# Positions added by VectorE where embedding rows leave PSUM, and row fetches in the first two groups of a pair

### What does this kernel compute?

```python
def _forward(x, emb, pos, Wq, bq, Wk, bk, Wv, bv, Wo, bo, W1, b1, W2, b2):   # x: 32 x 256 token ids
    h = emb[x] + pos[:s][None]                 # emb 8000 x 128, pos rows 0..255
    def layer(h, p):                           # 8 heads of 64, 4 layers, causal softmax attention
        o = attention(h, p)
        h = h + (o @ wo + bo_)
        ff = jax.nn.relu(h @ w1 + b1_) @ w2 + b2_
        return h + ff
    ...
# then a recurrent block (normalised input, conv, linear scan, gelu gate), added to h,
# then a mixture of 8 experts (top 2) on the normalised h, added to h
```

### Which lines change?

The positions are kept turned (`posT`) from the first stage on, in place of `pos_rows`. GpSimd no longer adds positions to the fetched rows; TensorE turns the rows as fetched, and DVE adds `posT` where it takes the turned block out of PSUM to `hT` (before, ScalarE copied it). DVE waits for ScalarE's copy from the same bank ahead of that. TensorE waits for the fetch itself, where it had waited for the addition. GpSimd issues the fetches of rows 0 and 1 at the end of group 0 and of rows 2 and 3 at the end of group 1 (before: groups 1 and 2), each behind the turning of the row that it overwrites. ScalarE's wait ahead of splitting the new rows now looks at DVE's count.

```diff
@@ -71,7 +71,7 @@
-def embed_stage(nc, hT, ident, ids, emb, pos, index, pos_rows, pairs, beside=None):
+def embed_stage(nc, hT, ident, ids, emb, pos, index, posT, pairs, beside=None):
     vocab = emb.shape[0]
     n_tiles = ids.shape[0] * ids.shape[1] // P
...
@@ -83,7 +83,7 @@
         wrap = pool.sbuf("wrap", [n_tiles, P])
         index_now = [pool.sbuf(f"index_now{t}", [P, 1], U32) for t in range(RING)]
         rows = [pool.sbuf(f"rows{t}", [P, P]) for t in range(RING)]
-        posT = pool.sbuf("posT", [P, SEQ])
+        pos_rows = pool.sbuf("pos_rows", [P, 2, P])
         turned = [pool.bank(f"turned{t}") for t in range(RING)]
         setup_ps = pool.bank("setup_ps")
         pos_ps = pool.bank("pos_ps")
...
@@ -212,7 +212,7 @@
         self.load(sp, 0)
-def layers_stage(nc, hT, ident, weights, emb, index, pos_rows, embedded):
+def layers_stage(nc, hT, ident, weights, emb, index, posT, embedded):
...
@@ -319,7 +319,6 @@
         index_copied = pool.sem("index_copied")
         gathered = [pool.sem(f"gathered{t}") for t in range(4)]
-        rows_ready = pool.sem("rows_ready")
         zeroed = pool.sem("zeroed")
         bias_turned = pool.sem("bias_turned")
         setup_done = pool.sem("setup_done")
...
@@ -415,14 +414,8 @@
                                       bass.IndirectOffsetOnAxis(ap=index_now[t][:, 0:1], axis=0))\
                   .then_inc(gathered[t], DMA)
-            def add_position(g, t):
-                gp.wait_ge(gathered[t], (g + (1 - embedded)) * DMA)
-                gp.tensor_tensor(rows[t][:, :], rows[t][:, :], pos_rows[:, t % 2, :], ALU.add).then_inc(rows_ready, 1)
-
             for t in range(4):
                 gather(embedded, t)
-            for t in range(4):
-                add_position(embedded, t)
             def hidden_lo_of(g, n):
                 gp.wait_ge(hidden_hi_made, g * FS + (n + 1))
...
@@ -446,11 +439,8 @@
                     if has_prev and j >= 2:
                         for n in (2 * j - 4, 2 * j - 3):
                             hidden_lo_of(g - 1, n)
-                    if gathers and j >= 2:
-                        for t in (2 * j - 4, 2 * j - 3):
-                            add_position(g + 3, t)
-                    if gathers and 1 <= j < 3:
-                        for t in (2 * j - 2, 2 * j - 1):
+                    if gathers and j < 2:
+                        for t in (2 * j, 2 * j + 1):
                             gp.wait_ge(turned, (g * UNITS + t) * 2 + 1)
                             gather(g + 3, t)
...
@@ -511,7 +501,7 @@
                 first_ps, second_ps = unit_ps[k % 2]
                 if embed:
-                    pe.wait_ge(rows_ready, g * 4 + (k + 1))
+                    pe.wait_ge(gathered[k], g * DMA + DMA)
                 pe.wait_ge(normed, unit * 4 + 2)
                 if embed:
                     pe.transpose(second_ps[:, SEQ:SEQ + P], rows[k][:, :], ident[:, :])
...
@@ -703,9 +693,14 @@
                 dve.wait_ge(exped, unit * 4 + 4)
                 dve.reciprocal(inverse[k % 2][:, :], sums[k % 2][:, :]).then_inc(inverted, 1)
-            def take_turned(g, k):
+            def take_turned(g, k, embed=False):
                 unit = g * UNITS + k
                 dve.wait_ge(turned, unit * 2 + 2)
+                if embed:
+                    dve.wait_ge(turned_out[1], unit + 1)
+                    half = k % 2 * P
+                    dve.tensor_tensor(columns(hT, g * PAIR + (2 * PAIR + k * P), P), unit_ps[k % 2][1][:, SEQ:SEQ + P],
+                                      posT[:, half:half + P], ALU.add)
                 dve.tensor_copy(probsT[k % 2][:, 0:4 * P], unit_ps[k % 2][0][:, :]).then_inc(turned_out[0], 1)
             def take_heads(g, j):
...
@@ -837,7 +832,7 @@
                     at = take(GROUPS[j][0], at)
                     if j == 0 and place == "second":
                         change_1(layer, last_read=(piece_base(g - 1), pieces_by_place(True, True).index(("f", 3))))
-                    take_turned(g, 2 * j)
+                    take_turned(g, 2 * j, embed and j < 2)
                     at = take(GROUPS[j][1], at)
                     if j == 1 and has_prev:
                         split_c(g - 1)
...
@@ -847,7 +842,7 @@
                     if j == 3 and place == "second":
                         dve.wait_ge(h2_made, g + (PAIRS - 1))
                         change_2(layer)
-                    take_turned(g, 2 * j + 1)
+                    take_turned(g, 2 * j + 1, embed and j < 2)
                     at = take(GROUPS[j][3], at)
                     if j == 0 and place == "last":
                         change_qk(layer + 1, last_read=(base, OWN.index(("q", 3))))
...
@@ -890,11 +885,9 @@
                     act.activation(own, own, ACT.Exp, bias=least[k % 2][:, q:q + 1], scale=-1.0,
                                    accum_out=sums[k % 2][:, q:q + 1]).then_inc(exped, 1)
-            def take_turned(g, k, embed=False):
+            def take_turned(g, k):
                 unit = g * UNITS + k
                 act.wait_ge(turned, unit * 2 + 1)
-                if embed:
-                    act.activation(columns(hT, g * PAIR + (2 * PAIR + k * P), P), unit_ps[k % 2][1][:, SEQ:SEQ + P], ACT.Copy)
                 act.activation(probsT[k % 2][:, 4 * P:6 * P], unit_ps[k % 2][1][:, 0:2 * P], ACT.Copy)\
                    .then_inc(turned_out[1], 1)
...
@@ -943,20 +936,20 @@
                     if j == 1 and has_prev:
                         split_c(g - 1)
                     if j == 2 and embed:
-                        act.wait_ge(turned_out[1], g * UNITS + 4)
+                        act.wait_ge(turned_out[0], g * UNITS + 4)
                     if j == 2 and has_next:
                         split_h(g + 2, parity)
                     at = take(GROUPS[j][0], at)
-                    take_turned(g, 2 * j, embed and j < 2)
+                    take_turned(g, 2 * j)
                     at = take(GROUPS[j][1], at)
                     if j == 3 and place == "second":
                         act.wait_ge(fed, g - 1)
                         make_hi("2", hi_2)
                     if GROUPS[j][2][0] != "f":
                         at = take(GROUPS[j][2], at)
-                        take_turned(g, 2 * j + 1, embed and j < 2)
+                        take_turned(g, 2 * j + 1)
                     else:
-                        take_turned(g, 2 * j + 1, embed and j < 2)
+                        take_turned(g, 2 * j + 1)
                         at = take(GROUPS[j][2], at)
                     at = take(GROUPS[j][3], at)
                     if j == 1 and place == "first":
...
@@ -1936,10 +1929,10 @@
         with ExitStack() as early:
             first = Pools(nc, early, "first")
             index = first.sbuf("index", [P, tokens // P], U32)
-            pos_rows = first.sbuf("pos_rows", [P, 2, P])
+            posT = first.sbuf("posT", [P, SEQ])
             weights = LayerWeights(first, (Wq, bq, Wk, bk, Wv, bv, Wo, bo, W1, b1, W2, b2))
-            embed_stage(nc, hT, ident, x, emb, pos, index, pos_rows, 2, beside=weights.load_first)
-            layers_stage(nc, hT, ident, weights, emb, index, pos_rows, 2)
+            embed_stage(nc, hT, ident, x, emb, pos, index, posT, 2, beside=weights.load_first)
+            layers_stage(nc, hT, ident, weights, emb, index, posT, 2)
         X = whole.sbuf("X", [P, tokens])
         with ExitStack() as middle:
             weights = RecurrentWeights(Pools(nc, middle, "recw"),
```

### What does the profiler show before the change?

How to read it: one execution, slowest core, us unless ns; L and a number is a source line. 1 busy time by engine, 2 the same in 40 slices (tenths; PEclk the granted TensorE clock), 3 DMA queues, 4 the chain that set the end, 5 groups by cost and what they waited for, 6 DMA issues and landing times. The chain is left out here.

```text
span 3166.9 us, 62620 instructions
## 1 busy us (share of the span) xinstructions
PE 2971.2 (94%) x19816; PEld 2281.9 (72%) x19816; DVE 2200.7 (69%) x7381; ACT 2016.4 (64%) x6255; POOL 1716.5 (54%) x2842
## 2 busy tenths in 40 slices
PE   6899999999999999999999999999988578799999
PEld 4677777777777777777777777777764224699998
DVE  4677777788887788888877887888765565433333
ACT  3666666777777777777777777777755332344444
POOL 5777777766666676666666666666662230000000
PEclk9999999999999999999999999999999799899999
DMA  2000000000000000000000000000000000000000
GB/s 56 8 8 8 8 8 8 2 1 21 2 1 1 1 1 1 21 2 2 1 1 1 1 1 1 2 1 1 1 3 2 0 0 27 4 11 10 10 10 10
DMA packets 23116, 20.78 MB, mean 7 GB/s; under 512 B 3768, under 2 KB 19760, under 8 KB 22832
## 3 DMA queue, kind: packets, MB, share of 16 engines
q1 hardware_dynamic: 20784, 13.10, 1.4%
q0 software_dynamic: 2048, 4.20, 0.9%
HBM read 13.09 MB, written 4.19 MB: 5 GB/s over the span
## 5 line engine op out<-in xcount | busy, mean ns | idle before, releaser
L439 POOL TENSOR_SCALAR lay_probs<-lay_probs,lay_inverse 128x256 f32<-128x256 f32 (+1 forms) x2048 | 887.0, 452 | 658.7 <-DVE lay_inverse L704 642.8
L890 ACT ACTIVATE lay_probs<-lay_probs,lay_least 128x256 f32<-128x256 f32 (+1 forms) x2048 | 903.3, 442 | 445.3 <-DVE lay_least L695 445.3
L695 DVE CUSTOM_DVE_ANT_0 lay_probs<-lay_ps_unit,lay_mask 128x256 f32<-128x256 f32 (+1 forms) x2048 | 589.6, 353 | 62.9 <-PE lay_ps_unit L502 62.4
L709 DVE COPY lay_probsT<-lay_ps_unit 128x512 f32<-128x512 f32 x512 | 351.2, 686 | 180.1 <-PE lay_ps_unit L527 178.6
L502 PEld LDWEIGHTS lay_ps_unit<-lay_K,lay_Q 64*128 64x128 f32 x4096 | 333.6, 187 | 124.9 <-issue 92.1
L502 PE MATMUL lay_ps_unit<-lay_K,lay_Q 64*128 64x256 f32 (+1 forms) x4096 | 406.8, 338 | 8.2 <-DVE lay_probsT L709 8.2
L890 ACT ACTIVATION_READ_ACCUMULATOR lay_probs<-lay_probs,lay_least 128x1 f32 x2048 | 382.6, 187 | 0.0
L429 POOL TENSOR_TENSOR lay_hidden_lo<-lay_hidden,lay_hidden_hi 128x512 fp32r<-128x512 f32 x256 | 323.6, 1283 | 17.7 <-ACT lay_hidden_hi L883 17.7
L1898 DVE SCALAR_TENSOR_TENSOR exp_total<-exp_ps_y,exp_route_now,exp_total 128x128 f32<-128x128 f32 x512 | 144.2, 344 | 271.9 <-PE exp_ps_y L1814 271.9
L1861 ACT ACTIVATE exp_hidden<-exp_ps_hidden,exp_b_col 128x512 f32<-128x512 f32 x256 | 175.9, 687 | 244.0 <-PE exp_ps_hidden L1804 244.0
L405 POOL TENSOR_TENSOR lay_O_lo<-lay_O,lay_O_hi 128x512 fp32r<-128x512 f32 x256 | 329.2, 1286 | 0.7 <-ACT lay_O_hi L912 0.7
(11 more groups left out here) (289 smaller groups left out, 6538.0 us busy)
## 6 DMA issues: line engine op xcount, KB each, us to landing
out<-exp_total SPq DMA_DIRECT2D x16, 256.0 KB, 2.3
first_raw<-in_L_tok_W SPq DMA_DIRECT2D x8, 256.0 KB, 5.1
first_raw_q<-in_L_tok_Wq SPq DMA_DIRECT2D x4, 256.0 KB, 2.6
first_raw_k<-in_L_tok_Wk SPq DMA_DIRECT2D x4, 256.0 KB, 2.9
first_raw_v<-in_L_tok_Wv SPq DMA_DIRECT2D x4, 256.0 KB, 3.8
first_raw_o<-in_L_tok_Wo SPq DMA_DIRECT2D x4, 256.0 KB, 4.6
all_expert_w<-in_L_ffn_w SPq DMA_DIRECT2D x1, 1024.0 KB, 5.3
all_expert_w<-in_L_ffn_w SPq DMA_DIRECT2D x8, 128.0 KB, 4.7
```

What stands on the lines that cost most here:

```text
L439: gp.tensor_scalar(probs[k % 2][:, a:b], probs[k % 2][:, a:b], inverse[k % 2][:, q:q + 1], 1.0, ALU.mult, ALU.mult)\
L695: dve.tensor_tensor_reduce(out=probs[k % 2][:, a:b], in0=unit_ps[k % 2][h][:, own:own + width], in1=mask[:, 2 * P - width:2 * P], scale=SC ...
L709: dve.tensor_copy(probsT[k % 2][:, 0:4 * P], unit_ps[k % 2][0][:, :]).then_inc(turned_out[0], 1)
L890: act.activation(own, own, ACT.Exp, bias=least[k % 2][:, q:q + 1], scale=-1.0, accum_out=sums[k % 2][:, q:q + 1]).then_inc(exped, 1)
```

### How long did it take before?

| | before |
|---|---|
| median of three runs | 3168.95 us (3167.53 to 3169.7) |
| profiled execution | 3168.74 us, span 3166.9 us |
| TensorE matmul busy | 2971.2 us (94%) |
| VectorE (DVE) busy | 2200.7 us (69%) |
| ScalarE (ACT) busy | 2016.4 us (64%) |
| GpSimd (POOL) busy | 1716.5 us (54%) |

### Did it help?

Run time went down by 1.8%.

| | before | after |
|---|---|---|
| median | 3169.32 us (3167.53 to 3172.02, 4 runs) | 3112.33 us (3110.78 to 3112.37, 4 runs) |
| ratio, 95% interval | | 0.9818 [0.9801, 0.9835] |
| span of the profiled execution | 3166.9 us | 3110.6 us |
| TensorE busy | 2971.2 us | 2952.4 us |

The kernel became 57 us (1.8%) faster. The two spans differ by 56.3 us. Of these, 18.8 us are TensorE's busy time (2971.2 - 2952.4): the same 19816 matmuls ran quicker. The other 37.5 us are idle time of TensorE. The matmuls come in the same order in both, so stretches can be compared by count. The stretch with the fetching pairs, from the 401st to the 3501st matmul, took 493.8 us before and 439.2 us after: 54.6 us less, 16.8 us of them busy time.

What follows compares the result with a forecast made beforehand. The prediction took TensorE to bound the layer stage. It expected 43 us saved in the fetching pairs, less 7 us charged for additions on DVE: 36 us less, so 3133 us, range 3112 to 3156.

Steps and rivals of the forecast that it cites:

- TensorE bounds the stage: Layer stage: TensorE is busy nearly all the time, except in the thirteen pairs that also fetch embedding rows.
- the fourth group was 4.8 us too long: Fetching pairs: the fourth of four groups took 13.67 us against 8.87 us for the first, some 62 us over thirteen.
- the fetches fit into the idle time of the first group: GpSimd, first group: idle 4.25 us before the next normalisation, just the room of two fetches of about 2 us each.
- the waits for probabilities nearly vanish: TensorE in fetching pairs: waits for GpSimd's normalised probabilities, 29.7 us in 13 waits, should nearly vanish.
- main term: Fetching pairs: vanishing waits for probabilities and the slow matmuls behind them save about 3.3 us a pair, 43 us in all.
- 29.7 us of waiting over its thirteen pairs: TensorE waiting for GpSimd's normalised probabilities in the fetching pairs, read as 29.7 us in 13 waits.
- some of the late copies of the third group: DVE, third group: some late copies were expected to stay after the change; no size given.
- slow matmuls behind the gap: TensorE: matmuls run slower after a wait for probabilities; their saving is counted within the 3.3 us a pair.
- The charge of 7 us for DVE's additions: DVE: added PSUM additions and waits for ScalarE's copy mostly hide; second group's scores may start 0.3 to 0.6 us late.
- The way to end slower: First group's fetches only shift the wait into the second; 28 late DVE copies cost 14 us: 3183 us; slower 0.06.

### Why was the prediction right in direction and too small?

**The main cause** is the place of the two fetches in GpSimd's queue. With the fetches alone moved to the first two groups the kernel took 0.983 and, in a second run, 0.9872 of the time before; with the additions alone moved to DVE 0.9942; with both 0.9818. With all of the change but the fetches in the third and fourth groups it took 1.0022. A fetch costs GpSimd about 2.0 us (0.19 of index copy, 0.78 of waiting for it, 0.97 to 1.05 of issue), and in the third group two of them stood ahead of a normalisation that TensorE needed next. In the first group GpSimd had waited 4.25 us for DVE anyway; after the change 0.35 us of it are left. The stretch with the fetching pairs, counted between the same two matmuls (the 401st and the 3501st) in every trace, shows it without the rest of the kernel: 493.8 us before, 439.2 us after, 441.4 and 453.7 us with the fetches alone moved, 479.9 us with the additions alone, 505.5 us with the additions on DVE and the fetches in the third and fourth groups.

**Right:** TensorE bounds the stage; the fourth group was 4.8 us too long; the fetches fit into the idle time of the first group; the waits for probabilities nearly vanish (from 29.7 us to 1.6 us between 150 and 760 us).

**The step that failed** is the size of the main term: "about 3.3 us a pair, 43 us in all", less 7 us for DVE's additions, where the kernel became 57 us faster. It measured 4.7 us a pair: a pair took 40.24 us before (the mean of eight, from the wait that ends at 152.21 us to the one at 474.13 us) and 35.54 us after. Over the whole stretch of the fetching pairs it came to 54.6 us. The other 1.7 us between the spans lie outside it (the first 400 matmuls took 2.5 us longer after, the last 3816 took 3.5 us less) and belong to no step: in a second execution of the changed kernel those last matmuls took 778.9 us, against 774.3 us in the first and 777.8 us before. The prediction had read the whole excess of a slow group, 4.8 us, and then took less, for three reasons:

- Its 29.7 us of waiting over its thirteen pairs are 2.3 us each. That window starts at 150 us and misses the first of the pairs, and there were 12 and not thirteen with such a wait: the first has no work of a previous pair in its groups. The 12 waits make 32.5 us, 2.7 us each: 3.06 us in an ordinary pair, 0.87 to 2.47 us in the four with a late copy.
- It kept "some of the late copies of the third group" and put no number to them. The four before made 7.4 us of waits, and none of them is left after. With the additions alone moved they were gone as well; with the fetches alone moved two were left in one run and seven in the other. So it is the move of the additions, not of the fetches, that removed them; no run separates DVE's new additions from the work that left GpSimd and ScalarE. The late copy comes from DVE's subtraction of two SBUF operands, which lasts 3.5 us in place of 0.7 us when GpSimd's instructions hold it up. In the kernels with the additions on GpSimd it starts 0.24 us into one of the eight instructions of GpSimd's normalisation and was held up in 4 of 12 pairs before, in 2 and 7 of 12 with the fetches alone. In the kernel after and with the additions alone it starts 0.12 to 0.14 us into one, in all these pairs but one at 0.24 us, and was held up in none. That this place decides is not shown, since no run moved it alone.
- Its 3.3 us left 1.0 us a pair for slow matmuls behind the gap. TensorE's busy time in the stretch fell by 16.8 us, 1.4 us for each of 12 pairs, and that is what remains after the slower scores of the next paragraph.

**The charge of 7 us for DVE's additions** was too high, but its mechanism was there: the second group's subtraction stands between two copies and lasted 1.70 us in place of 0.76 us, and the scores behind it took 1.98 us in place of 1.58 us. A pair took 35.54 us in place of 35.27 us in an undisturbed pair with the fetches alone moved; 12 times these 0.27 us are some 3 us in all, an estimate. In return the late copies went with the additions. Side by side, the whole change took 3117.52 us and the fetches alone 3133.96 us.

**The way to end slower**, that the first group's fetches only shift the wait into the second, did not come: two fetches of 2.0 us fit into 4.25 us. Where they do not fit, the wait does come: with the fetches in the third and fourth groups TensorE waited 28.2 us behind the one pair of fetches and 11.6 us behind the other.

### What carries over to other kernels?

An in-order queue has to be balanced by group, not by its sum: with the additions on DVE in both, the stretch with the fetches was 40.7 us longer (479.9 us against 439.2 us) when two of them stood where GpSimd was full instead of where it had been waiting. To size the gain, take the whole excess of a slow group over a normal one, times the groups that have it (here 4.8 us times 12, 57.6 us, against 54.6 us measured); adding up single waits of a window missed slow matmuls and late copies here. When two parts of a change each bring something, run each alone: here the smaller part also removed the late copies, whose number (two and seven) made the time of the larger part alone uncertain.

### What did the runs show of the hardware?

DVE's subtraction of two SBUF operands and GpSimd's instructions shut each other out. In the kernel after, the subtraction of the second group lies beside GpSimd's:

```profile
308.12 1.70 DVE L720 TENSOR_TENSOR lay_c_lo<-all_hT,lay_c_hi 128x512 fp32r<-128x512 f32 x1
...
307.99 1.28 POOL L404 TENSOR_TENSOR lay_O_lo<-lay_O,lay_O_hi 128x512 fp32r<-128x512 f32 x1
309.22 0.64 POOL L410 COPY lay_index_now<-first_index 128x1 uint32<-128x1 uint32 x1
...
316.62 0.78 DVE L731 TENSOR_TENSOR lay_h_lo<-all_hT,lay_h_hi 128x512 fp32r<-128x512 f32 x1
...
313.84 3.80 POOL L432 TENSOR_SCALAR lay_probs<-lay_probs,lay_inverse 128x256 f32<-128x256 f32 x8 [0.21 <-DVE lay_inverse L694]
```

The first subtraction ends 0.55 us after GpSimd's (309.27 to 309.82), 1.70 us long in place of 0.76 us before, and GpSimd's index copy then takes 0.64 us where it takes 0.19 us elsewhere. The second subtraction gets in, and the normalisation beside it takes 3.80 us; with the fetches alone moved, one ahead of a subtraction that was held up took 3.25 us. The Trainium skill, "SBUF — State Buffer", section "Who interferes with whom", says that a DVE instruction with two SBUF inputs contends with a GpSimd instruction that reads SBUF, that the shared ports are an exclusive lock, and that issue order decides who blocks. The lock agrees with the 0.55 us by which the subtraction outlasts GpSimd's last instruction ahead of it, here and in a pair with the fetches alone moved, where it lasted 3.50 us. The order of the starts does not account for that second case: the subtraction started at 360.25 us, and two of GpSimd's instructions that started later, at 360.70 and 361.93 us, ended before it. DVE's copies from PSUM kept their length (690 ns before, 681 ns after), which agrees with the rule of the Trainium skill, same page and section, that a DVE instruction with at most one SBUF input outside the two-port modes does not contend with GpSimd.

TensorE's granted clock did not follow the length of the gap alone. After a gap of 3.06 us, ending at 192.54 us in the kernel before, it stayed at 1.00 (2.4 GHz). After one of 2.22 us, ending at 308.75 us with the additions alone moved, it fell to 0.50 (1.2 GHz); a pair without such a fall took 38.2 us there and one with it 39.8 us (distances of the waits' ends: 270.51, 308.75, 348.59). Of the ten distances from 154.27 to 541.27 us in that execution, all behind gaps of 2.20 to 2.24 us, three are of the longer kind. Stretches (length, TensorE busy and matmuls, the other engines, clock, DMA) of the kernel before, and of the kernel with the additions alone moved:

```profile
194.50:196.50 2.00, 2.00 (x14) 1.46 (x14) 1.41 (x3) 1.60 (x3) 2.00 (x3) 1.00 0.00 0
```

```profile
306.50:308.70 2.20, 0.03 (x1) 0.00 (x0) 0.85 (x3) 1.01 (x2) 1.92 (x4) 1.00 0.30 41
308.70:310.70 2.00, 1.92 (x10) 1.49 (x11) 0.69 (x1) 0.38 (x1) 2.00 (x6) 0.89 0.08 14
310.70:312.70 2.00, 2.00 (x9) 1.61 (x8) 0.66 (x1) 0.92 (x2) 2.00 (x3) 0.50 0.00 0
312.70:314.70 2.00, 2.00 (x12) 1.50 (x12) 1.23 (x3) 0.75 (x2) 1.93 (x2) 0.75 0.00 0
```
